# First cross attention: scores through three PSUM banks, score blocks of the maxima taken two and one at a time

**Trace summary.** One profiled execution on the slowest core, in us unless ns is written; L12 is line 12 of the kernel. 1 busy time (PEld: TensorE's weight loads), 2 busy tenths in 40 slices (PEclk: granted clock), 3 DMA queues, 4 the chain that ended last, 5 costly groups with the idle time before them and its releaser, 6 DMA issues. The chain is left out here.

```text
span 828.0 us, 11944 instructions; the slowest of 8 cores (814.2 to 828.0 us)
## 1 busy us (share of the span) xinstructions
PE 758.6 (92%) x4601; PEld 512.0 (62%) x4601; DVE 442.9 (53%) x652; ACT 382.9 (46%) x714; POOL 418.0 (50%) x236
## 2 busy tenths in 40 slices
PE   6999999699999999998999889779899999997994
PEld 4888877554444444445898677446675666654783
DVE  1444442577887888616443223343577676416653
ACT  4423322036666666755552331345333666663651
POOL 3320001157988777882535374554423667782450
PEclk9999999899999999999999999899999999999998
DMA  6999869941234430203550545750899082003530
GB/s 170 290 296 174 183 172 129 243 116 32 61 90 90 91 91 16 87 2 94 173 178 26 165 153 98 160 150 2 191 208 203 14 191 102 2 1 89 155 100 29
DMA packets 56170, 99.77 MB, mean 120 GB/s; under 512 B 6054, under 2 KB 31526, under 8 KB 53030
## 3 DMA queue, kind: packets, MB, share of 16 engines
q1 hardware_dynamic: 56108, 98.95, 47.8%
HBM read 76.45 MB, written 22.28 MB: 119 GB/s over the span
## 5 line engine op out<-in xcount | busy, mean ns | idle before, releaser
L1205 POOL TENSOR_TENSOR attn_pair<-attn_prob 128x768 f32<-128x768 f32 (+1 forms) x98 | 198.7, 2036 | 85.6 <-ACT attn_prob L1457 66.4
L1457 ACT ACTIVATE attn_prob<-attn_ps_t 128x384 f32<-128x384 f32 (+1 forms) x384 | 181.4, 524 | 106.9 <-PE attn_ps_t L1283 103.6
L1543 DVE TENSOR_REDUCE attn_mx<-sums 128x1 f32<-128x1024 f32 x132 | 157.5, 1215 | 54.7 <-PE sums L1234 53.9
L1283 PE MATMUL attn_ps_t<-attn_early_q_st,attn_early_k_st 99*128 99x384 f32 (+1 forms) x512 | 135.3, 355 | 4.1 <-ACT attn_prob L1457 2.8
L1283 PEld LDWEIGHTS attn_ps_t<-attn_early_q_st,attn_early_k_st 99*128 99x128 f32 x512 | 79.2, 188 | 95.5 <-ACT attn_prob L1457 79.9
L1234 PE MATMUL sums<-attn_early_k_st,attn_early_q_st 96*128 96x512 f32 x264 | 82.3, 401 | 1.7 <-DVE attn_mx L1543 1.7
L2032 POOL TENSOR_TENSOR ff_w_lo<-feed_attn,ff_w_hi 128x1024 fp32r<-128x1024 f32 x16 | 41.7, 2611 | 45.4 <-ACT ff_w_hi L1972 45.4
L2012 DVE TENSOR_TENSOR ff_h_lo<-ff_h,ff_h_hi 128x384 fp32r<-128x384 f32 (+1 forms) x32 | 34.2, 1069 | 54.2 <-ACT ff_h L1986 54.1
L283 POOL MEMSET attn_early_k_st<- 3x4096 f32 (+1 forms) x4 | 17.5, 4364 | 86.2 <-DVE ctx_t_lo L796 80.4
L757 ACT ACTIVATE ctx_t_hi<-ctx_ps_y,columns 128x512 fp32r<-128x512 f32 (+1 forms) x36 | 24.4, 679 | 76.1 <-PE ctx_ps_y L699 67.0
L796 DVE SCALAR_TENSOR_TENSOR ctx_t_lo<-ctx_ps_y,columns,ctx_t_hi 128x512 fp32r<-128x512 f32 (+1 forms) x36 | 26.2, 735 | 62.2 <-ACT ctx_t_hi L757 62.2
(11 more groups left out here) (277 smaller groups left out, 1523.0 us busy)
## 6 DMA issues: line engine op xcount, KB each, us to landing
attn_early_k_st<-k_hi SPq DMA_DIRECT2D x64, 256.0 KB, 8.6
k_hi<-ctx_t_hi SPq DMA_DIRECT2D x32, 256.0 KB, 7.5
k_lo<-ctx_t_lo SPq DMA_DIRECT2D x32, 256.0 KB, 8.6
attn_early_k_st<-k_lo SPq DMA_DIRECT2D x32, 256.0 KB, 8.6
feed_attn<-in_L_xattn_W SPq DMA_DIRECT2D x16, 512.0 KB, 6.4
feed_attn<-in_L_xattn_w SPq DMA_DIRECT2D x16, 512.0 KB, 4.8
piece_stage<-in_ctx SPq DMA_DIRECT2D x8, 512.0 KB, 4.1
ctx_x<-in_ctx SPq DMA_DIRECT2D x3, 1024.0 KB, 10.9
```

Source lines behind the costliest of these rows:

```text
L1205: nc.gpsimd.tensor_tensor(pair[:, pair_slot(n), :], prob[:, slot_of(u, 2 * p), :], prob[:, slot_of(u, 2 * p + 1), :], ALU.add).then_inc(pa ...
L1283: mm = nc.tensor.matmul(to, k_slot(slot)[0:ROWS, g, k * P:(k + 1) * P], q_st[0:ROWS, slot, g * queries:(g + 1) * queries], start=True, sto ...
L1457: nc.scalar.activation(prob[:, slot_of(u, k), j * BANK:(j + 1) * BANK], ps_t[:, j, 0:BANK], ACT.Exp, scale=SCALE).then_inc(exp_done, 1)
L1543: nc.vector.reduce_max(mx[:, u % 2, n:n + 1], tile, AX.X).then_inc(s_done, 1)
```

**Old kernel.**

| | before |
|---|---|
| median of 3 runs | 827.66 us (826.98 to 833.38) |
| the profiled execution | 829.96 us |
| its span on the slowest core | 828.0 us |
| spans of the 8 cores | 814.2 to 828.0 us |
| granted TensorE clock, mean per core | 0.972 to 0.985 |
| busy share PE, DVE, ACT, POOL | 92%, 53%, 46%, 50% |

**Reference program.**

```python
q = (x @ Wq + bq).reshape(b, t, NUM_HEADS, HEAD_DIM)          # 16 heads of 32
k = (inp @ Wk + bk).reshape(b, s, NUM_HEADS, HEAD_DIM)        # 2048 keys
v = (inp @ Wv + bv).reshape(b, s, NUM_HEADS, HEAD_DIM)
attn = jnp.einsum('bthd,bshd->bhts', q, k)
attn = jax.nn.softmax(attn / jnp.sqrt(jnp.float32(HEAD_DIM)), axis=-1)
out = jnp.einsum('bhts,bshd->bthd', attn, v).reshape(b, t, DIM)
```

**Modification.** For the attention that has `quads` (the first cross attention, 384 queries):

- the scores of the second pass go round three banks in place of two: the third is bank 3 of `ps_y`, and TensorE waits for the exponential three tiles back, not two;
- the first pass has 16 tiles in place of 12, of one block of 512 keys (even numbers, in `ps_s` place 1) or two blocks (odd numbers, place 0) by turns; a tile waits for the last use of its own place;
- `FILL` has one tile in every one of the 16 steps, `LEAD` is 6 in place of 5, and tiles 3 and 4 change their order;
- a unit's maxima are kept by block (6 x 4 numbers, was 6 x 2), and the last step over them is a reduction, not a maximum of two operands.

The blocks, matmuls, exponentials and operands are otherwise the same.

```diff
-    NS = QB * HALVES // TILE_BLOCKS
+    NS = 16 if quads else QB * HALVES // TILE_BLOCKS
+    SCORE_BANKS = 3 if quads else 2
+    MAXIMA = S // CH if quads else HALVES
...
-    LEAD = min(5, NS - 1)
+    LEAD = 6 if quads else min(5, NS - 1)
...
-        FILL = [["tile", "values"], ["tile"], ["tile"], ["values"],
-                ["tile", "values"], ["tile"], ["tile", "values"], ["sums"],
+        FILL = [["tile", "values"], ["tile"], ["tile"], ["tile", "values"],
+                ["tile", "values"], ["tile"], ["tile", "values"], ["tile", "sums"],
                 ["tile", "values"], ["tile"], ["tile", "values"], ["tile"],
-                ["tile", "turn", "values"], ["tile"], ["values"], ["sums"]]
+                ["tile", "values", "turn"], ["tile"], ["tile", "values"], ["sums", "tile"]]
...
+    order = [0, 1, 2, 4, 3, *range(5, NS)] if quads else list(range(NS))
...
+    place = [i % 2 if not quads else int(use[0] == "tile" and use[2] % 2 == 0) for i, use in enumerate(uses)]
+    in_front = [next((j for j in reversed(range(i)) if place[j] == place[i]), None) for i in range(len(uses))]
...
+        t_banks = [ps_t[:, 0, :], ps_t[:, 1, :]] + [ps_y[:, 3, :]] * (SCORE_BANKS - 2)
...
+        def blocks_of(n):
+            return [n // 2 * 3] if n % 2 == 0 else [n // 2 * 3 + 1, n // 2 * 3 + 2]
...
+                if quads:
+                    for j, block in enumerate(blocks_of(n)):
+                        qb, part = divmod(block, MAXIMA)
...
+                        mm = nc.tensor.matmul(ps_s[:, at, j, :], q_st[0:3 * HD, slot, qb * P:(qb + 1) * P],
+                                              k_slot(slot)[0:3 * HD, g, part * CH:(part + 1) * CH], start=True, stop=True)
+                    mm.then_inc(s_ready, 1)
+                    return
...
-                if i >= 2:
-                    before = uses[i - 2][0]
-                    pe.wait_ge(s_done if before == "tile" else row_done, uses_up_to[i - 2][before])
+                if in_front[i] is not None:
+                    before = uses[in_front[i]][0]
+                    pe.wait_ge(s_done if before == "tile" else row_done, uses_up_to[in_front[i]][before])
...
-                    wait_from(pe, exp_done, 2 * (u * KB + k) + j - 1)
+                    wait_from(pe, exp_done, 2 * (u * KB + k) + j + 1 - len(t_banks))
...
-                        to = ps_t[:, j, i * queries:(i + 1) * queries]
+                        to = t_banks[(2 * (u * KB + k) + j) % len(t_banks)][:, i * queries:(i + 1) * queries]
...
+                if quads:
+                    blocks = blocks_of(n)
+                    nc.vector.reduce_max(mx[:, u % 2, blocks[0]:blocks[-1] + 1], ps_s[:, at, 0:len(blocks), :], AX.X).then_inc(s_done, 1)
+                    return
...
+                if quads and maxima_h > 2:
+                    nc.vector.reduce_max(top[:], halves, AX.X).then_inc(top_chain, 1)
```

More of the change, by code:

```diff
@@ L904, in attention @@
     if quads:
-        assert KB == 16 and NS == 12
+        assert KB == 16 and QB * MAXIMA == 24
         QUAD_STEPS = (12, 4)
-        FILL = [["tile", "values"], ["tile"], ["tile"], ["values"],
-                ["tile", "values"], ["tile"], ["tile", "values"], ["sums"],
+        FILL = [["tile", "values"], ["tile"], ["tile"], ["tile", "values"],
+                ["tile", "values"], ["tile"], ["tile", "values"], ["tile", "sums"],
                 ["tile", "values"], ["tile"], ["tile", "values"], ["tile"],
-                ["tile", "turn", "values"], ["tile"], ["values"], ["sums"]]
+                ["tile", "values", "turn"], ["tile"], ["tile", "values"], ["sums", "tile"]]
     if KB == 3:
@@ L923, in attention @@
     AHEAD = int(bool(keys and keys.tiles_done))
-    assert not AHEAD or NS == 12 and HALVES == 2 and G == 2
+    assert not AHEAD or quads and HALVES == 2 and G == 2
     assert not ending or not masked and NS == 16 and G == 4
@@ L927, in attention @@
     PIECE_BEHIND = (2, 4, 7, 10)
-    uses = [("tile", 0, n) for n in range(NS) if not APART] + [("turn", 0)]
-    to_come = [(u, n) for u in range(1, UNITS) for n in range(NS)]
+    order = [0, 1, 2, 4, 3, *range(5, NS)] if quads else list(range(NS))
+    uses = [("tile", 0, n) for n in order if not APART] + [("turn", 0)]
+    to_come = [(u, n) for u in range(1, UNITS) for n in order]
     done = {"values": 0, "sums": 0}
@@ L997, in attention @@
         b_row = prob[:, PR - 1, 0:D]
-        mx = core.sbuf("mx", [P, 2, QB * HALVES])
+        mx = core.sbuf("mx", [P, 2, QB * MAXIMA])
         warm = core.sbuf("warm", [P, 1])
@@ L1227, in first_pass @@
                     wait_from(pe, keys.q_loaded[slot], (u // SLOTS + 1 - (keys.direct and slot == 0)) * 48)
+                if quads:
+                    for j, block in enumerate(blocks_of(n)):
+                        qb, part = divmod(block, MAXIMA)
+                        g = qb * P // queries
+                        if part == 0 and qb * P % queries == 0:
+                            pe.wait_ge(k_loaded[slot][g], (u // SLOTS + 1) * 48)
+                        mm = nc.tensor.matmul(ps_s[:, at, j, :], q_st[0:3 * HD, slot, qb * P:(qb + 1) * P],
+                                              k_slot(slot)[0:3 * HD, g, part * CH:(part + 1) * CH], start=True, stop=True)
+                    mm.then_inc(s_ready, 1)
+                    return
                 g = qb * P // queries
@@ L1260, in use @@
             def use(i):
-                if i >= 2:
-                    before = uses[i - 2][0]
-                    pe.wait_ge(s_done if before == "tile" else row_done, uses_up_to[i - 2][before])
+                if in_front[i] is not None:
+                    before = uses[in_front[i]][0]
+                    pe.wait_ge(s_done if before == "tile" else row_done, uses_up_to[in_front[i]][before])
                 if uses[i][0] == "turn":
-                    turn_maxima(i % 2, uses[i][1])
+                    turn_maxima(place[i], uses[i][1])
                 else:
-                    first_pass(i % 2, *uses[i][1:])
+                    first_pass(place[i], *uses[i][1:])
             def second_pass(u, k):
@@ L1456, in exps @@
                     act.wait_ge(t_ready, 2 * (u * KB + k) + j + 1)
-                    nc.scalar.activation(prob[:, slot_of(u, k), j * BANK:(j + 1) * BANK], ps_t[:, j, 0:BANK], ACT.Exp,
+                    nc.scalar.activation(prob[:, slot_of(u, k), j * BANK:(j + 1) * BANK], t_banks[(2 * (u * KB + k) + j) % len(t_banks)][:, 0:BANK], ACT.Exp,
                                          scale=SCALE).then_inc(exp_done, 1)
@@ L1495, in _ @@
                 nc.scalar.activation(hi[:], w_stage[i], ACT.Copy).then_inc(w_hi_done, 1)
-            maxima(uses.index(("turn", 0)) % 2, 0)
+            maxima(place[uses.index(("turn", 0))], 0)
             if side:
@@ L1510, in _ @@
                     if k == TURN_STEP and u < LAST:
-                        maxima(uses.index(("turn", u + 1)) % 2, u + 1)
+                        maxima(place[uses.index(("turn", u + 1))], u + 1)
             values_out(LAST)
@@ L1529, in _, with tile_max @@
             CHAIN = 4
-            def tile_max(at, u, n):
-                dve.wait_ge(s_ready, (u - APART) * NS + n + 1)
+            def tile_max(at, u, n, count):
+                dve.wait_ge(s_ready, count)
+                if quads:
+                    blocks = blocks_of(n)
+                    nc.vector.reduce_max(mx[:, u % 2, blocks[0]:blocks[-1] + 1], ps_s[:, at, 0:len(blocks), :], AX.X).then_inc(s_done, 1)
+                    return
                 tile = ps_s[:, at].rearrange("p a b -> p (a b)")
@@ L1548, in split_maxima @@
                 wait_from(dve, s_done, (u + 1 - APART) * NS)
[L1549 to L1553, removed]
+                maxima, maxima_h = (keys.maxima[:], HALVES) if AHEAD and u == 0 else (mx[:, u % 2], MAXIMA)
+                halves = maxima.rearrange("p (q h) -> p q h", h=maxima_h)
+                if quads and maxima_h > 2:
+                    nc.vector.reduce_max(top[:], halves, AX.X).then_inc(top_chain, 1)
+                    wait_from(dve, row_ready, u)
+                    nc.vector.reduce_max(parts[:, :, 0], halves, AX.X).then_inc(top_chain, 1)
+                else:
+                    nc.vector.tensor_tensor(top[:], halves[:, :, 0], halves[:, :, HALVES - 1], ALU.max).then_inc(top_chain, 1)
+                    wait_from(dve, row_ready, u)
+                    nc.vector.tensor_tensor(parts[:, :, 0], halves[:, :, 0], halves[:, :, HALVES - 1], ALU.max).then_inc(top_chain, 1)
                 dve.wait_ge(top_chain, at + 2)
@@ L1599, in use @@
                     _, u, n = uses[i]
-                    tile_max(i % 2, u, n)
+                    tile_max(place[i], u, n, uses_up_to[i]["tile"])
                     if n == NS - 1:
```

**Estimate beforehand.** TensorE was taken to set the first cross attention's pace, interrupted by waits for banks. A net gain of 1 us a unit over seven units, nearly nothing in the last, made 7 us; the forecast was 820.5 us, range 813 to 829.

**After the run.** Slower: a run takes 0.79% more time than it did.

| | before | after |
|---|---|---|
| median of 21 runs each | 828.57 us | 836.51 us |
| ratio after to before | | 1.0079, 95% interval 1.0063 to 1.0096 |
| the profiled execution, and its longest span | 829.96 us, 828.0 | 837.17 us, 835.6 |
| mean of the 8 cores' spans | 823.2 us | 828.2 us |
| first turn of maxima to the last, mean of 8 cores | 171.1 us | 174.9 us |

The medians are over all 21 runs; the ratio leaves out those in which one die had a lower clock, and by it the kernel became slower by 0.8%. 836.51 us lies outside the predicted range. The last two lines add up to 5.0 us, and so do the mean spans: all of it lies in the stage that was changed. The median rose by 7.9 us and the longest span by 7.6.

The account below looks back on a forecast made before the run.

Parts of the forecast that it names:

- The third bank removes waits for exponentials, at most 9 us in all: First cross attention, second pass: a third score bank saves some 0.2 us in up to 6 steps, at most 1.2 a unit.
- The even spread of the tiles shortens VectorE's bursts and TensorE's waits for a maximum: First cross attention, first-pass tiles: spreading them evenly should shorten VectorE's bursts and TensorE's waits for maxima; no separate size given.
- VectorE's work grows by 0.6 us a unit, to nearly 90%: Maxima of a unit: 15.2 us for 14.6, so VectorE is busy 20.6 of about 23.2 us and holds up tiles more.
- The third bank and the plan as separate terms: Units of the first cross attention: bank saving and tile spread, against VectorE's added work, net 1 us gained a unit.
- The last unit gains almost nothing: Last unit of the first cross attention: nearly no gain, because GpSimd's additions pace it.
- The strongest other way: Each unit: VectorE or unequal places cost TensorE 0.5 us more than the bank saves; near 831 us, no own chance given.

**Why the prediction was wrong.**

The prediction was 820.5 us, 813 to 829; the time is 836.51 us, 0.8% above the kernel before. The main cause: the new tiles make TensorE wait for VectorE's maxima, and that costs more than the third score bank gives. With each maximum taken over half the keys, and every matmul in place, the stretch between the first and the last turn of the maxima fell from 173.3 to 162.9 us in the changed kernel, and only from 170.8 to 166.4 us in the kernel before. The change is worth 3.5 us when VectorE is light and costs 2.5 us when it is not. The last turn now stands later in its step; counted from unit to unit, which leaves this out, the two figures are 3.9 and 2.0 us.

- **The third bank removes waits for exponentials, at most 9 us in all: right.** With only this bank taken away again the stretch took 179.9 us, so the bank is worth 6.6 us. Short steps went from 1.03 or 1.19 us to 0.92.
- **The even spread of the tiles shortens VectorE's bursts and TensorE's waits for a maximum: this is the step that failed.** TensorE's weight loads ahead of a tile waited 19.1 us for maxima, for 2.6 before. A unit, which is two heads, has 16 steps, and the old plan left steps 3, 7, 14 and 15 without a tile; VectorE could catch up in them. The new plan puts a tile of two blocks into each. Units 3 and 5 bear that: the four steps took 8.25 us for 5.71, which is 0.32 us a block, and the unit is 0.5 us shorter. Where VectorE is later, TensorE waits: step 7 took 2.74 to 2.78 us in units 1, 2, 4 and 6 and 1.80 in units 3 and 5, and step 12, with the turn, took 3.91 us in unit 1 and 2.45 in units 3 and 5. Unit 1 alone lost 1.9 us against the kernel before, and unit 0 1.25.
- **VectorE's work grows by 0.6 us a unit, to nearly 90%: right for the maxima, too small for the whole.** The maximum of one block took 0.68 us and that of two 1.22, as priced. But over units 1 to 5 VectorE was busy 21.72 us a unit for 20.08, which is 1.6 more. Its quad additions rose from 1.79 to 2.03 us, the first subtraction of the split from 0.17 to 0.60, and in unit 1 the last one took 1.67. The prediction had no term for VectorE's operations getting longer where they meet GpSimd's.
- **The third bank and the plan as separate terms: not so.** With two score banks the new tiles cost 9.1 us (179.9 against 170.8), and giving the maxima their fourth bank back returned 1.0 us of it. A step with one block can't get shorter when it waits for an exponential: with two score banks step 2 took 1.11 us (1.13 before), with three 0.79. How the remaining 8.1 us divide between such steps and VectorE wasn't isolated at two banks.
- **The last unit gains almost nothing: the right bound, but it lost.** TensorE reached its last sums 2.0 us sooner after the last turn, but the GpSimd addition that they wait for did not come sooner: they began 27.4 us after the turn before the change and 27.3 after. The idle stretch grew from 1.74 to 3.57 us (core 3), and the matmuls behind it ran at the lower clock, on all eight cores, where it had been two. With idle matmuls in that stretch the end took 32.3 us on every core, for 33.5 to 34.2.
- **The strongest other way was VectorE or tiles of unequal places, 0.5 us a unit more than the bank saves, 831 us: the right mechanism, but not all of the cost.** It asked for 3.5 us, and at full clock the stretch lost 2.5. VectorE's part is shown; what the two unequal places cost with three score banks wasn't tried. Left out was the clock. On seven of eight cores, for two before, the granted clock also fell inside the stretch, which takes its mean from 173.3 to 174.9 us and the worst two cores to 177.1; the end added 1.1 us.

The longest of these waits, in step 12 of unit 1, core 3 after the change, us of PE, PEld, DVE, ACT, POOL, then granted clock:

```profile
217.00:218.00 1.00, 0.79 (x4) 0.37 (x2) 0.96 (x3) 0.97 (x3) 1.00 (x2) 1.00 0.00 0
218.00:219.00 1.00, 0.00 (x0) 0.00 (x0) 1.00 (x2) 0.58 (x2) 1.00 (x2) 1.00 0.00 0
219.00:220.00 1.00, 0.39 (x1) 0.19 (x1) 1.00 (x2) 0.00 (x0) 1.00 (x1) 1.00 0.00 0
220.00:221.00 1.00, 1.00 (x10) 0.27 (x10) 1.00 (x2) 0.00 (x0) 0.92 (x2) 0.72 0.00 0
221.00:222.00 1.00, 1.00 (x11) 0.78 (x7) 1.00 (x2) 0.15 (x1) 1.00 (x1) 0.50 0.03 8
```

TensorE is idle while VectorE is busy in every microsecond, and then, after an idle stretch of 1.82 us, works at 0.50, which is 1.2 GHz. Six other cores lost their clock behind the same wait. The Trainium skill (TensorE: Matmul & The Clock Gate, "What's actually happening") has a clock gate that lets through half of the pulses of 2.4 GHz after the engine was idle; the trace agrees on the two levels, 1.00 and then 0.50.

Whether the turn's new place behind the products with the values was to blame was also tried: with it put back ahead of them the stretch took 177.5 to 179.2 us, at a clock of 0.96 to 0.97, and units 3 and 5, at full clock, 23.63 us for 23.44. It wasn't.

**What to carry to other kernels.**

When two engines pass tiles back and forth through a few banks, read the empty steps of the plan as slack of the slower one: evening out TensorE's steps took VectorE's time to catch up, though it was idle for 15% of the stretch. To know what a bank or a plan is worth, make the other engine's work light in both kernels: here it turned +2.5 us into -3.5 us, and says that the maxima had to be cheaper before the third bank could pay. Look at such a loop unit by unit: a mean over units 1, 3 and 5 shows a loss of 0.3 us, where two of them gained 0.5 and one lost 1.9. Count an operation at the length that it has beside its neighbours: VectorE's additions grew although nothing in them was changed. An engine that arrives sooner at a wait that another engine ends gains nothing, and can lose its clock there.

**What the runs showed that was not expected.**

- An idle stretch of TensorE of 1.82 us in the middle of the attention was followed by a granted clock of 0.50 for about 3 us (core 3), and 3.57 us of idle before the last sums by matmul groups of 1.43 and 1.53 us in place of 0.83. Core 5 had the same wait, 1.81 us, and kept 1.00 through the whole stretch.
- VectorE's small subtractions of the split took 0.17 us before and up to 1.67 us after, though their operands have 6 columns. VectorE on core 3 after, then GpSimd:

```profile
216.59 0.58 DVE L1588 TENSOR_TENSOR attn_rest<-attn_top,attn_parts 128x6 f32<-128x6 f32 x1
217.09 0.16 DVE L1589 TENSOR_TENSOR attn_parts<-attn_top,attn_parts 128x6 bf16<-128x6 f32 x1
217.29 1.67 DVE L1591 TENSOR_TENSOR attn_parts<-attn_rest,attn_parts 128x6 bf16<-128x6 f32 x1
```

```profile
215.32 5.38 POOL L1219 TENSOR_TENSOR attn_pair<-attn_prob 128x768 f32<-128x768 f32 x3
```

One operation of 5.38/3 = 1.79 us ends near 217.1, the next near 218.9; the two slow subtractions end at 217.17 and 218.96. It looks as if they were held until a GpSimd addition was done; that is read from the times. The run with quad additions of 96 columns in place of 768 points the same way: they took 0.25 us where GpSimd had stopped and 1.31 in the mean, so most of their time doesn't come from their columns. No run moves the split away from GpSimd's additions. The Trainium skill (SBUF — State Buffer, "SBUF: two separate sides") says that VectorE with two inputs in SBUF and a GpSimd operation that reads SBUF take one shared port pair in turn, each for a whole instruction; the trace agrees. A quad addition of VectorE took 0.95 us where GpSimd had stopped (248.05 on core 3) and 2.03 us in the mean, and the maxima, which read one operand from PSUM, kept their 1.22 us. In the new plan the split falls where GpSimd is at work, which adds to VectorE's lateness just ahead of the turn, by 1.5 us in unit 1 (1.67 for 0.17).
